# Writing out every loop over batches, tiles and expert pairs in a two-layer gated transformer kernel

**Profiler page.** How to read it: one execution, slowest core, us unless ns; L and a number is a source line. 1 busy time by engine, 2 the same in 40 slices (tenths; PEclk the granted TensorE clock), 3 DMA queues, 4 the chain that set the end, 5 groups by cost and what they waited for, 6 DMA issues and landing times.

```text
span 2251.3 us, 38774 instructions
## 1 busy us (share of the span) xinstructions
PE 1968.3 (87%) x11898; PEld 1393.7 (62%) x11899; DVE 1298.9 (58%) x3013; ACT 757.8 (34%) x2192; POOL 864.7 (38%) x840
## 2 busy tenths in 40 slices
PE   3898888988999999469999999999999969988886
PEld 2566666665777777347777777777777754433332
DVE  6878888885644444237777767676766632222221
ACT  3323333224322222255554545454545411111110
POOL 5556655544543333142333333333333241222121
PEclk9999999999999999669999999999999989999998
DMA  7432222223333333321111111111111268999995
GB/s 257 130 85 92 77 84 84 84 90 103 104 102 101 102 102 95 135 95 67 67 67 67 67 68 66 68 67 67 67 67 67 99 259 348 404 402 407 401 410 156
DMA packets 113560, 319.47 MB, mean 142 GB/s; under 512 B 31298, under 2 KB 39490, under 8 KB 105220
## 3 DMA queue, kind: packets, MB, share of 16 engines
q1 hardware_dynamic: 86388, 264.83, 31.6%
q0 software_dynamic: 26880, 52.68, 8.2%
q10 hardware_dynamic: 144, 0.03, 0.0%
HBM read 257.33 MB, written 62.33 MB: 142 GB/s over the span
## 4 chain that ended last, share of the span: by engine, by line
PE 24%; DMA 16%; DVE 9%; issue 6%; ACT 2%; POOL 1%; DVEq 0%; SPq 0%; POOLq 0%; ACTq 0%
DMA out<-routed_ym,routed_place 15%; PE attn_ffn_ps L343 10%; PE attn_score_ps L1430 3%; PE attn_tr_ps L1443 3%; DVE attn_nmax L1744 2%; PE attn_out_ps L1457 2%; PE attn_route_ps L1475 2%; PE attn_score_ps L1433 1%; ACT attn_pr L1596 1%; PE attn_tr_ps L1400 1%; DVE attn_norm_stats L305 1%; PE attn_ffn_ps L1412 1%; DVE attn_hot L1794 1%; DVE attn_silu_gate L1832 1%; DVE attn_silu_gate L1831 1%
## 5 line engine op out<-in xcount | busy, mean ns | idle before, releaser
L1596 ACT ACTIVATE attn_pr<-attn_score_ps,attn_nmax 128x128 f32<-128x128 f32 x496 | 201.5, 418 | 203.7 <-DVE attn_nmax L1744 203.7
L1707 POOL DMA_INDIRECT list<-attn_pair,attn_pos x192 | 190.8, 994 | 65.2 <-issue 61.0
L343 PE MATMUL attn_ffn_ps<-attn_xnT_high,second_ffn_wgu_high 128*128 128x256 f32 x704 | 206.0, 293 | 8.3 <-DVE attn_hT_low L1836 8.1
L343 PE MATMUL attn_ffn_ps<-attn_xnT_low,second_ffn_wgu_high 128*128 128x256 f32 x704 | 197.4, 280 | 0.0
L343 PE MATMUL attn_ffn_ps<-attn_xnT_high,second_ffn_wgu_low 128*128 128x256 f32 x704 | 197.3, 280 | 0.0
L315 POOL TENSOR_SCALAR attn_norm_var_eps<-attn_norm_mean_var 128x2 f32<-128x2 f32 x32 | 7.9, 247 | 478.0 <-DVE attn_norm_mean_var L309 477.9
L543 PE MATMUL wkv_ffn_ps<-wkv_xnT,wkv_wg 128*128 128x256 f32 x512 | 146.2, 436 | 25.2 <-DVE wkv_x L858 24.1
L1988 POOL DMA_INDIRECT out<-routed_ym,routed_place x32 | 50.2, 1568 | 294.3 <-DMA out<-routed_ym,routed_place 263.5
L1744 DVE TENSOR_REDUCE attn_nmax<-attn_score_ps 128x2 f32<-128x256 f32 x248 | 126.4, 551 | 63.7 <-PE attn_score_ps L1433 62.8
L343 PEld LDWEIGHTS attn_ffn_ps<-attn_xnT_high,second_ffn_wgu_high 128*128 128x128 f32 x704 | 133.0, 189 | 18.9 <-DVE attn_hT_low L1836 12.2
L1030 POOL DMA_INDIRECT y<-routed_ys,first_ffn_pair x72 | 73.3, 1018 | 186.0 <-DVE routed_ys L1186 176.3
(11 more groups left out here) (286 smaller groups left out, 4803.4 us busy)
## 6 DMA issues: line engine op xcount, KB each, us to landing
second_ffn_room<-in_w_gu SPq DMA_DIRECT2D x16, 2816.0 KB, 30.7
second_ffn_more<-in_w_gu SPq DMA_DIRECT2D x16, 2816.0 KB, 31.1
second_ffn_room<-in_w_down SPq DMA_DIRECT2D x16, 1536.0 KB, 24.1
second_ffn_more<-in_w_down SPq DMA_DIRECT2D x16, 1536.0 KB, 25.1
wkv_x<-in_x SPq DMA_DIRECT2D x32, 512.0 KB, 4.0
second_ffn_room<-y SPq DMA_DIRECT2D x32, 512.0 KB, 5.6
wkv_vT<-in_ctxT SPq DMA_DIRECT2D x16, 512.0 KB, 4.3
xn<-wkv_xn SPq DMA_DIRECT2D x16, 512.0 KB, 2.8
```

What stands on the lines that cost most here:

```text
L343: ins = nc.tensor.matmul(out, a[i], b[j], start=start and n == 0, stop=stop and n == 2)
L1596: nc.scalar.activation(pr[u % 2][:, a, j:2 * j + 1, :].rearrange("p k t -> p (k t)"), score_ps[:, a, KEYS[j]], ACT.Exp, bias=nmax[u % 2][: ...
L1707: nc.gpsimd.indirect_dma_start(io["list1"], bass.IndirectOffsetOnAxis(ap=pos[b.s][:, j, k:k + 1], axis=0), pair[b.s][:, j, k, :], None, bo ...
```

**Old kernel.**

| what | value |
|---|---|
| median of 3 runs | 2246.73 us (2244.1 to 2248.29) |
| the profiled execution | 2253.1 us, span 2251.3 us |
| busy: PE, DVE, ACT, POOL | 87%, 58%, 34%, 38% |
| instructions in the profile | 38,774 |
| instruction queues q8 and q14 | 88 packets, 1.44 MB and 60 packets, 0.49 MB |

**Task.**

```python
x = x + tanh(g_xattn[0]) * _L0_xattn_ref(16, 256, 512, w, u, _layernorm(x), ctx_2048)   # a recurrence over time (WKV)
x = x + tanh(g_ffn[0])   * _L0_ffn_ref(_layernorm(x), ...)      # 8 experts, top 2, and a shared expert of 512
x = x + tanh(g_xattn[1]) * _L1_xattn_ref(_layernorm(x), ctx_2048, ctx_2048)   # 16 heads of 32, causal, 256 keys
x = x + tanh(g_ffn[1])   * _L1_ffn_ref(_layernorm(x), ...)      # 64 experts, top 6, at most 64 tokens each, shared 704
```

**Patch.**

`turns` and `rounds` go; every caller now uses `unrolled`, which builds the same turns in the same order with plain numbers in place of the loop's register. The waits, the transfers and the operations of a turn stay as they are, but the numbers that they wait for are constants. This applies to ten streams with loops over batches (five engines in each of two stages), five over tiles, and PE's and SP's over pairs; the other streams over pairs had no loop before.

```diff
-def turns(eng, count, turn, ways=2):
-
-
-    assert count % ways == 0
-    for n in range(ways + 1):
-        turn(Turn(n, n // ways, n % ways, count, ways))
-    with eng.Fori(1, count // ways - 1) as j:
-        for n in range(1, ways + 1):
-            turn(Turn(ways * j + n, j + n // ways, n % ways, count, ways))
-    for n in range(count - ways + 1, count):
-        turn(Turn(n, n // ways, n % ways, count, ways))
-
-
-def unrolled(eng, count, turn, ways):
+def unrolled(count, turn, ways=2):
 
     for n in range(count):
         turn(Turn(n, n // ways, n % ways, count, ways))
-
-
-def rounds(eng, count, turn, ways):
-
-    for n in range(ways):
-        turn(Turn(n, 0, n, count, ways))
-    with eng.Fori(1, count // ways) as j:
-        for n in range(ways):
-            turn(Turn(ways * j + n, j, n, count, ways))
...
-                turns(sp, TILES0, turn, WAYS0)
+                unrolled(TILES0, turn, WAYS0)
...
-        turns(pe, B, turn)
+        unrolled(B, turn)
...
-        turns(dve, B, turn)
+        unrolled(B, turn)
...
-        rounds(sp, PAIRS1, turn, WAYS1)
+        unrolled(PAIRS1, turn, WAYS1)
...
-        turns(pe, PAIRS1, turn, WAYS1)
+        unrolled(PAIRS1, turn, WAYS1)
```

More of the change, by code:

```diff
@@ L105, in last @@
 def last(count, ways=2):
-    return Turn(count - 1, count // ways - 1, ways - 1, count, ways)
-def turns(eng, count, turn, ways=2):
-    assert count % ways == 0
-    for n in range(ways + 1):
-        turn(Turn(n, n // ways, n % ways, count, ways))
-    with eng.Fori(1, count // ways - 1) as j:
-        for n in range(1, ways + 1):
-            turn(Turn(ways * j + n, j + n // ways, n % ways, count, ways))
-    for n in range(count - ways + 1, count):
-        turn(Turn(n, n // ways, n % ways, count, ways))
-def unrolled(eng, count, turn, ways):
+    return Turn(count - 1, (count - 1) // ways, (count - 1) % ways, count, ways)
+def unrolled(count, turn, ways=2):
     for n in range(count):
         turn(Turn(n, n // ways, n % ways, count, ways))
-def rounds(eng, count, turn, ways):
-    for n in range(ways):
-        turn(Turn(n, 0, n, count, ways))
-    with eng.Fori(1, count // ways) as j:
-        for n in range(ways):
-            turn(Turn(ways * j + n, j, n, count, ways))
 FIRST, LAST = first(B), last(B)
@@ L478, in _ @@
                 begin.stores(sp, io)
-                turns(sp, B, turn)
+                unrolled(B, turn)
                 sp.wait_ge(y_done, B)
@@ L589, in _ @@
                 pe.wait_ge(fold_s, 1)
-                turns(pe, B, lambda b: turn(b, not b.first and b.before(), b.third and b.before().before(), not b.last and b.after()))
+                unrolled(B, lambda b: turn(b, not b.first and b.before(), b.third and b.before().before(), not b.last and b.after()))
                 turn(None, LAST, LAST.before(), None)
@@ L672, in _ @@
                 recurrence_exps(FIRST)
-                turns(act, B, turn)
+                unrolled(B, turn)
                 tanh_gate(LAST.before(), M0 - 1)
@@ L734, in _ @@
                 pool.wait_ge(begin.stored, begin.STORED)
-                turns(pool, B, turn)
+                unrolled(B, turn)
                 norm2.pool(nc, pool, LAST)
@@ L1046, in _ @@
                 gather(first(TILES0, WAYS0).after().after())
-                turns(pool, TILES0, turn, WAYS0)
+                unrolled(TILES0, turn, WAYS0)
                 place(last(TILES0, WAYS0))
@@ L1108, in _ @@
                 inputs(first(TILES0, WAYS0))
-                turns(pe, TILES0, turn, WAYS0)
+                unrolled(TILES0, turn, WAYS0)
                 hidden(last(TILES0, WAYS0))
@@ L1150, in _ @@
                 down_high(0)
-                turns(act, TILES0, turn, WAYS0)
+                unrolled(TILES0, turn, WAYS0)
                 hidden(last(TILES0, WAYS0))
@@ L1203, in _ @@
                 down_low(0)
-                turns(dve, TILES0, turn, WAYS0)
+                unrolled(TILES0, turn, WAYS0)
                 outputs(last(TILES0, WAYS0))
@@ L2004, in _ @@
             c.late.gather(nc, io, i)
-        unrolled(pool, PAIRS1, turn, WAYS1)
+        unrolled(PAIRS1, turn, WAYS1)
         add(last(PAIRS1, WAYS1).before())
@@ L2116, in _ @@
         inputs(first(PAIRS1, WAYS1))
-        unrolled(act, PAIRS1, turn, WAYS1)
+        unrolled(PAIRS1, turn, WAYS1)
         scaled(last(PAIRS1, WAYS1).before())
@@ L2178, in _ @@
         dve.wait_ge(zeros_s, 3)
-        unrolled(dve, PAIRS1, turn, WAYS1)
+        unrolled(PAIRS1, turn, WAYS1)
         merged(last(PAIRS1, WAYS1).before())
```

**Estimate beforehand.** The prediction took the second layer's attention stage as bound by TensorE, fed by the other engines with little slack. It summed 15 + 2 + 1 = 18 us off 2246.7, so 2229 us, with a range of 2219 to 2241.

**Outcome.** Change in run time: -0.95%.

The kernel with everything written out takes 2226.61 us (median of 4 runs, 2224.8 to 2228.58), beside 2246.67 us before on the same chip: a ratio of 0.9905, with a 95% interval of 0.9879 to 0.9931, 20 us faster. Its profiled execution has a span of 2223.1 us, against 2251.3. The two profiled executions are no typical ones: the one before took 2253.1 us, 6.4 more than the median, and the one after 2224.8 us, 1.8 less, so the profiles lie 28 us apart where the medians lie 20 apart.

The account below looks back on a forecast made before the run.

Parts of the forecast that it names:

- They are not worth 25 us, since TensorE works on from its queue: Second layer's attention loop: VectorE's five idle waits at back edges, 25.2 us, cost less than that, as TensorE works on meanwhile.
- the attention loss: Second layer's attention stage: twelve turns at 53.99 us against 52.35 straight lose up to 19.6 us; 15 counted.
- The discount: Attention stage: some of the up to 19.6 us is no back edge, so 15 us was counted.
- TensorE's own back edge: Attention loop: no price given; TensorE's waits of that kind stay at or below 1.5 us in the row shown.
- The first experts' stage, 2 us: First layer's expert stage: a tile across a back edge takes 5.39 us against 4.99; six edges give 2.4, 2 counted.
- The first stage, 1 us: First layer's recurrence: no clear step found at the back edges, 1 us put down.
- The last stage, 0 us: Last stage: held by weight loads (0.93 of DMA time busy) and mostly written out already, so 0 us.
- The way to the other side: Longer straight code stalls on late instructions: 1.6 us in each of twelve attention turns, same in first layer, about 2255 us.
- its large term: Second layer's attention stage: 15 us gained by removing the loop's back edges.

**Why the prediction was right.**

The main cause of the gain is shown: VectorE's five taken back edges in the attention loop. At each, VectorE stood idle for 4.4 to 5.7 us, in which a packet of instructions was fetched. With that one loop put back into the written-out kernel, the time went from 2226.6 to 2247.0 us; with the attention loops of all five engines put back it was 2241.7 us. With the loops left as they were and only a prefetch hint on the back edges of VectorE and TensorE in the attention stage, the idle time fell from 25.2 to 1.9 us, and the kernel took 2237.1 us where before took 2248.2. So VectorE's edges carry most of the 15 us by which the attention loops lengthen the kernel; the rest of the 20 us comes from the other stages. In the attention stage of the trace of before, every edge of the two engines goes with a packet of instructions: 8 KB on q14 in the 4.4 to 5.7 us of each of VectorE's, 16 KB on q8 in the 3.3 to 3.8 us of each of TensorE's. In the first two stages VectorE's loop bodies are shorter (185 and 84 recorded instructions, against 352); no packet of instructions was moved in the 4 us behind any edge there, and its next instruction followed within 0.3 us. Whether it is the length that decides was not tried.

Point by point:

- "They are not worth 25 us, since TensorE works on from its queue": right in these profiles. TensorE's idle time over twelve batches fell by 8.0 us, a third of VectorE's 25.2.
- The prediction took the attention loss from the period of a batch, "up to 19.6 us", of which some "is no back edge, so I count 15": right in size. The twelve batches went from 647.8 to 628.7 us between the profiles, and in timed runs the kernel with only the attention loops kept was 15.1 us above the one without any. The discount has a ground in the trace of before: the five batches in which VectorE crosses an edge took 15.3 us more than five of 52.4 us, and 3.2 us more lay in two batches without such an edge, in which the clock fell. But these two were gone in the written-out kernel as well, so in the profiles the full 19.1 us were gained. That the timed runs give 15.1 and not 19.1 fits the profiled execution of before, which was 6.4 us over its median. To meet 15 within 0.1 us is luck: ten runs of the kernel with the attention loops spread over 13.5 us.
- The clock has no term in the prediction. It is a large part of the loss: TensorE's matmuls took 11.1 us longer over the twelve batches before than after, as the granted clock was 0.98 and then 1.00. Of the 20 us at half clock before, 7 lay in the two batches without an edge, and the kernel with the hints has the same two falls; what brings them is open. With only VectorE's loop in the kernel all four falls of the clock came in batches with an edge, and matmuls took 9.1 us longer.
- TensorE's own back edge was given no price, by TensorE's small waits: right. Put back alone it gave 2227.6 us, although its branch takes over 3 us. So here a long branch record on the engine that has work queued cost at most 1 us.
- The first experts' stage, 2 us: right. It took 353.8 us before and 351.7 after, and the tile across the first edge went from 5.39 to 4.98 us. The sixth edge cost 0.13 us and not 0.4.
- The first stage, 1 us: probably too small. With loops it took 460.4 us (before) and 457.4 us (with the hints, which leave this stage alone), written out 455.1 to 457.2 us in four kernels: about 3 us between the means, but the two groups all but touch. Part is one wait of TensorE on "issue" ahead of its router matmuls, early in the first pass of the loop, of 3.6 and 2.8 us in the two kernels with loops, which no kernel without them has. Its cause was not tried. The timed runs put all stages but attention at 0.33% (0.18 to 0.48), 7 us, where the prediction had 3; the profiles find about 5 of it in the first two stages, and the rest is within the interval.
- The last stage, 0 us: right within 1 us. It took 454.6 us before and 453.6 after, from the last residual of the attention stage to the end, with the DMA engines 0.93 busy.
- The way to the other side, stalls of the longer straight code: it did not come. The batches run at 52.4 us, as the straight turns did before. Its 2255 us does not follow from its own terms either: 1.6 us in each of twelve turns is 19.2 us, and as much again in the first stage would give over 2260 us.

The sum of 18 us was close to the measured 20.1 because its large term held, 15 against 15.1; what it lacked lies outside the attention stage, where it had 3 us and the timed runs show 5 (20.1 less 15.1) to 7. The clock's part in the large term was covered only because the estimate was read from the period of a batch and not from the idle time.

What stays open: why VectorE's edge is longer than TensorE's, 5 against 3.4 us, and longer still (29.3 us in five) when only its loop is kept. The next batch's loads are issued at the same time, with a DMA share of 0.94 in the stretch around the fourth edge, but no run separated the two.

**What to carry to other kernels.**

Look at the head of each engine's loop body for an "issue" wait that comes once in an iteration. It is worth what the engine that bounds the stage loses, best read from the period of a turn with and without an edge, and not the idle time itself, nor the length of the branch. If writing the loop out is not wanted, a prefetch hint on the back edge can take away most of it: here 11 of 15 us. Look as well at what TensorE's granted clock does just after it has run dry: here that cost about as much as the gaps. And look where the profiled execution lies among the timed ones before a difference of two profiles is taken for the gain: here 28 us against 20.

**What the runs showed of the hardware.**

- Around the fourth edge of the kernel before TensorE was idle for 2.0 of 3 us, and then ran for 7 us at a granted clock of 0.52, though it was busy throughout. Not every gap did this: at the first edge of that kernel it was busy for 2.87 of 4 us, at the first edge of the kernel with only VectorE's loop kept for 2.48 of 5 us (1203 to 1208), and the clock stayed at 1.00 both times. In this second kernel, around its fourth edge:

```profile
1524.00:1529.40 5.40, 5.40 (x31) 4.09 (x30) 0.24 (x2) 2.00 (x3) 3.40 (x6) 1.00 0.82 259
1529.40:1532.80 3.40, 1.55 (x10) 0.94 (x9) 2.80 (x5) 1.68 (x9) 1.15 (x1) 1.00 0.91 348
1532.80:1539.60 6.80, 6.80 (x35) 4.30 (x33) 2.78 (x5) 3.23 (x12) 6.16 (x5) 0.51 0.43 160
```

- The hinted loops fetched far less than the written-out code: 13 instruction packets in twelve batches, against 63 in the kernel after and 84 before (39 and 24 after, 52 and 32 before, on the two queues). With the hints none at all was moved from 1180 to 1720 us, in which VectorE and TensorE take five back edges each. So what was fetched of both loop bodies before 1180 us was used again in the iterations that followed, while without the hints q14 moved five packets between each edge of VectorE and its next one. VectorE's loop alone brought 18 more packets on q14 than the kernel after (42 against 24), TensorE's alone 13 more on q8 (52 against 39). Why the same instructions were fetched again without the hint, no run shows.
